# VectorE splits hT and xc ahead of adding h to the convolution's own sums, in odd steps

### What is the reference?

```python
h = relu(layernorm(x))
x = x + adj_norm @ (h @ W0) + b0                       # first layer
h = relu(layernorm(x))                                  # second layer works on h
c = bn2(conv17(relu(bn1(conv1(h)))))
x_conv = relu(c + h)                                    # "xc" in the kernel
x_nmp = exp(-dist(h @ w_se)) @ relu(h @ w_msg + b)      # "nmp"
r, z, n = gates([x_conv, x_nmp] @ w_ih, h @ w_hh)       # GRU cell
x = x + (1 - z) * n + z * h
```

### Which lines change?

In odd steps the two `add_h` calls, and the wait ahead of them, move from ahead of `split_h` and `split_xc` to behind them. Even steps keep their order, and no other engine's list is edited.

```diff
                 if q == 1 and exists(n):
                     join(h - 1, n, 1)
-                if q == 1 and exists(h):
-                    if exists(n):
-                        dve.wait_ge(cr_ready, n + 1)
-                    add_h(h, d, 0)
-                    add_h(h, d, 1)
                 if q == 0 and exists(n):
                     add_shared(h)
                     join(h, n, 0)
                 if exists(h + 1):
                     split_h(h + 1, (d + 1) % 4)
                 if exists(n):
                     split_xc(n)
+                if q == 1 and exists(h):
+                    if exists(n):
+                        dve.wait_ge(cr_ready, n + 1)
+                    add_h(h, d, 0)
+                    add_h(h, d, 1)
                 if exists(h):
                     split_nmp(h, q)
```

### What did one profiled run look like?

How to read it: one execution, slowest core, us unless ns; L and a number is a source line. 1 busy time by engine, 2 the same in 40 slices (tenths; PEclk the granted TensorE clock), 3 DMA queues, 4 the chain that set the end, 5 groups by cost and what they waited for, 6 DMA issues and landing times.

```text
span 384.4 us, 6984 instructions
## 1 busy us (share of the span) xinstructions
PE 363.0 (94%) x2301; PEld 328.2 (85%) x2301; DVE 295.5 (77%) x782; ACT 258.1 (67%) x578; POOL 170.6 (44%) x190
## 2 busy tenths in 40 slices
PE   5858999999999999999999999999999999999997
PEld 5647889897998979898898979898898979888986
DVE  5697888589795879589795879589795879466675
ACT  4678986768596766858597766867687666562342
POOL 3774877346251826337161825437162734131000
PEclk9878999999999999999999999999999999999999
DMA  7612002030030303011030303021030000000001
GB/s 284 199 58 84 0 3 84 0 107 5 13 99 0 111 0 113 1 68 43 0 109 0 109 0 109 0 61 48 2 110 0 29 3 28 2 28 2 27 2 55
DMA packets 9963, 19.16 MB, mean 50 GB/s; under 512 B 1104, under 2 KB 1616, under 8 KB 9808
## 3 DMA queue, kind: packets, MB, share of 16 engines
q1 hardware_dynamic: 9648, 18.36, 14.2%
q10 hardware_dynamic: 288, 0.47, 0.4%
HBM read 14.62 MB, written 4.19 MB: 49 GB/s over the span
## 4 chain that ended last, share of the span: by engine, by line
PE 66%; DVE 18%; issue 5%; ACT 4%; POOL 3%; DMA 2%; SPq 0%; DVEq 0%; ACTq 0%; POOLq 0%
PE psum L430 16%; PE psum L330 8%; PE psum L331 8%; PE psum L332 8%; PE psum L343 7%; PE psum L465 5%; PE psum L377 4%; DVE stretch_b L1036 3%; PE psum L402 3%; DVE kern L1016 3%; POOL rstd L1268 2%; PE psum L353 2%; DVE RES L926 2%; DMA X<-in_x 2%; DVE stats L894 2%
## 5 line engine op out<-in xcount | busy, mean ns | idle before, releaser
L1297 POOL TENSOR_TENSOR c_lo<-c,c_hi 128x512 fp32r<-128x512 f32 x16 | 26.1, 1634 | 98.3 <-DVE k_node L966 98.3
L1253 POOL TENSOR_TENSOR roots<-powers,minus_half 128x8 f32<-128x8 f32 x16 | 30.5, 1907 | 28.1 <-ACT adjT L659 13.7
L1016 DVE TENSOR_TENSOR kern<-kern,adjT 128x512 f32<-128x512 f32 x32 | 37.1, 1200 | 7.3 <-POOL shift L1270 4.2
L1025 DVE TENSOR_TENSOR nmp_lo<-psum,nmp_hi 128x512 fp32r<-128x512 f32 x16 | 11.1, 691 | 38.6 <-ACT nmp_hi L740 38.5
L1305 POOL TENSOR_TENSOR sums_lo<-sums,sums_hi 128x650 fp32r<-128x650 f32 x16 | 26.3, 1645 | 26.0 <-ACT sums_hi L690 26.0
L343 PE MATMUL psum<-adjT,h 128*128 128x256 f32 x128 | 33.6, 409 | 3.7 <-ACT h L665 3.7
L330 PE MATMUL psum<-hT_hi,w_hi 128*128 128x512 f32 (+1 forms) x65 | 28.9, 445 | 4.5 <-DVE hT_lo L933 4.5
L665 ACT ACTIVATE h<-X,shift,scale 128x128 f32<-128x128 f32 x64 | 26.6, 482 | 7.9 <-POOL shift L1259 7.9
L716 ACT ACTIVATE kL<-psum 32x256 fp32r<-32x256 f32 x32 | 12.0, 375 | 29.0 <-PE psum L445 28.6
L343 PEld LDWEIGHTS psum<-adjT,h 128*128 128x128 f32 x128 | 25.2, 208 | 7.2 <-ACT adjT L659 3.9
L465 PE MATMUL psum<-kern,msg 128*128 128x256 f32 x128 | 30.3, 379 | 0.0
(11 more groups left out here) (161 smaller groups left out, 1072.4 us busy)
## 6 DMA issues: line engine op xcount, KB each, us to landing
ADJ<-in_adj SPq DMA_DIRECT2D x32, 256.0 KB, 3.3
X<-in_x SPq DMA_DIRECT2D x15, 256.0 KB, 3.6
out_y<-stretch_a SPq DMA_DIRECT2D x15, 256.0 KB, 2.1
stretch_a<-in_taps SPq DMA_DIRECT2D x1, 1088.0 KB, 7.5
gates_f<-in_gates SPq DMA_DIRECT2D x1, 576.0 KB, 5.0
X<-in_x ACTq DMA_DIRECT2D x1, 256.0 KB, 2.8
out_y<-stretch_a SPq DMA_DIRECT2D x2, 128.0 KB, 1.8
small<-in_small ACTq DMA_DIRECT2D x1, 200.5 KB, 4.2
```

The lines of the kernel that those rows point to most:

```text
L1016: dve.tensor_tensor(edges[:, b], kern[:, b], adjT[d][:, b], ALU.mult).then_inc(edges_ready, 1)
L1253: pool.tensor_tensor(roots0[q][:], powers0[:], minus_half[:], ALU.pow).then_inc(roots0_ready, 1)
L1297: pool.tensor_tensor(c1_lo[:, :, 2 * q:2 * q + 2, 2:2 + QPH], c1[q][:, :, C1PAD:C1PAD + N].rearrange("p b (j f) -> p f b j", f=4), c1_hi[: ...
```

### How long did it take before?

| | |
|---|---|
| median of 3 runs | 386.84 us (384.94 to 387.23) |
| the profiled execution's own time | 386.16 us |
| its span | 384.4 us |
| PE (TensorE matmul) busy | 363.0 us, 94% |
| DVE (VectorE) busy | 295.5 us, 77% |
| ACT (ScalarE) busy | 258.1 us, 67% |
| POOL (GpSimd) busy | 170.6 us, 44% |
| chain that ended last | PE 66%, DVE 18%, issue 5%, ACT 4%, POOL 3%, DMA 2% |

### What did the forecast say?

TensorE was taken to bound the kernel between filling and draining; removing its whole 4.5 us wait on hT_lo over six odd steps gave 386.84 - 4.5 = 382.3 us, 1.2% less, range 380.3 to 384.8.

### Faster or slower?

Change in run time: -1.5%.

The changed kernel takes 380.98 us (median of 6 runs, 379.15 to 381.22) against 386.92 us (6 runs, 384.94 to 387.42): 5.94 us less, a ratio of 0.9846 with a 95% interval of 0.9818 to 0.9874. The profiled execution took 381.13 us, its span 379.3 us.

The account below looks back on a forecast made before the run.

Parts of the forecast that it names:

- That TensorE bounds the kernel around the change: Between filling and draining, TensorE sets the time; in 300 us nearly its only wait is for hT_lo, 4.5 us.
- That hT would be split in time, about 1.4 us early: Odd steps: VectorE's split of hT ends near 223.75 us, about 1.4 us before TensorE comes free at 225.17.
- That the two additions of h fit into VectorE's idle time ahead of the next split, that of nmp: Odd steps: the moved additions, 2.19 us, fill 224.4 to 226.6; nmp_lo could start near 227.5, still behind them.
- The stated way to a slower kernel, the additions outlasting their gap: Additions delay nmp_lo and gate sums; 0.4 us reaches TensorE in each of six steps, about 389 us; slower by over 1%: 0.03.
- That the wait's 4.5 us is what goes: TensorE's whole listed wait for hT_lo, ahead of the z gate's products in six odd steps, goes: 4.5 us.
- "some tenths" of restart: A TensorE restart without a gap may save some tenths of a us more, left within the range.
- The sign that the prediction named for those tenths: The first product after TensorE's wait shows 0.50 us, taken as a hint that a gapless restart may save more.
- That the same work elsewhere might give part back: The same work on all engines could return part of the gain where another operand is ready just in time; unsized.

### Why was the prediction right, and where its size was short?

**The main cause** is that TensorE, the busiest engine, no longer waits in six odd steps for VectorE's split of hT, the operation that reads the transposed h out of PSUM and writes its low part. Before, its wait for that split was listed at 4.5 us in all; with the change it is absent. From TensorE's first message product to its first product with xc, each of those steps now takes 3.11 us instead of 4.13: 1.02 us less, 6.1 us together, beside a measured 5.94 us (386.92 to 380.98, ratio 0.9846, 0.9818 to 0.9874). With the split of hT alone moved ahead of the two additions the kernel took 380.52 us; with the split of xc put ahead of that of hT, both behind the additions, the split of hT came 0.6 us later still and the kernel took 390.11.

**That TensorE bounds the kernel around the change: right.** With the change it is busy for 274.87 of the 275 us from 60 to 335 us, before for 270.52. The rows of before and of after, whose first numbers are the stretch, its length and TensorE's busy time:

```profile
60.00:335.00 275.00, 270.52 (x1746) 246.40 (x1745) 218.05 (x581) 195.62 (x443) 127.38 (x139) 1.00 0.13 44
```

```profile
60.00:335.00 275.00, 274.87 (x1777) 251.91 (x1777) 221.47 (x592) 198.55 (x449) 127.62 (x140) 1.00 0.13 44
```

**That hT would be split in time, about 1.4 us early: right.** It was done 1.27 us before the product that waits for it, and xc_lo 1.99 us before its own. The 1.27 is near the 1.4 partly by luck, as two misses go against each other: the split started 0.2 us sooner than reckoned, since it does not wait for the join of the convolution's sums, and the product that waits for it starts 0.36 us before the modelled end of the messages, from which the 1.4 was counted.

**That the two additions of h fit into VectorE's idle time ahead of the next split, that of nmp: right.** 0.79 us of that idle time is left. With the order of before and the additions cut to 16 of 512 columns the time was 380.89 us, so the full ones cost nothing that the runs resolve where they are now. The stated way to a slower kernel, the additions outlasting their gap, was 0.79 us away from starting.

**That the wait's 4.5 us is what goes: the term that was mis-sized.** The prediction took the sum of the listed waits as the gain and left "some tenths" of restart to the range. Start to start, the step lost 1.02 us and not 0.75, so the term is 6 x 1.02 = 6.1 us, and it is the range that took in the measured time. The sign that the prediction named for those tenths, the 0.50 us shown for the first product after the wait, was not one: with no wait the same product shows 0.58. The listed wait begins where the modelled end of the last matmul lies. In an undisturbed stream the next product starts 0.36 us before that end, and this overlap is lost too, less 0.08 us that the first product of the restarted stream is quicker to its follower. In the step shown this adds up: 0.74 + 0.36 - 0.08 = 1.02. With the split of xc put ahead of that of hT the listed wait was 1.35 us a step, and the step lost the same 0.27 us on top of it. The Trainium skill, "TensorE: Matmul & The Clock Gate", section "Step-by-step: what each phase is for", says that the drain of one matmul overlaps the fill of the next. The trace agrees only in that the next product starts 0.36 us before the modelled end; no run here shows how much of that is drain. The Trainium skill, "Perfetto Trace Analysis", section "Tensor Engine Instruction (MATMUL, LD_WEIGHTS)", says that the profiler estimates a matmul's end. No run here measures the true end, and the 1.02 us, counted from starts, does not depend on it.

**That the same work elsewhere might give part back: it did not.** With the change TensorE has one wait left between 60 and 360 us, 0.7 us on another operand, and it was there before.

One thing is hidden by the profile's listing of the wait under hT_lo: the product held up does not read the new hT. In step h the split is that of pair h + 1, while the z gate's first product reads the hT of pair h - 2; but it writes bank 6 of PSUM, the memory that takes TensorE's results, and there the transposed hT lies until VectorE's split has read it (in the program `ps_hT` and `ps_z` are both `bank[6]`). So the wait is for a bank to be read out. The Trainium skill, "PSUM — Partial Sum Buffer", section "PSUM bank collisions raise a hardware error", asks for semaphores that guard PSUM by bank and quadrant, or more simply by bank. The program guards bank 6 in this way. Giving the z gate another bank was not tried.

### What carries over to other kernels?

Where the bounding engine waits for one operation at the end of another engine's list, look at what stands ahead of that operation and when its result is read; work whose reader comes much later belongs behind it, in the next idle gap. It pays until the operation arrives just in time and nothing beyond: with only one of the two additions moved behind the splits the kernel took 380.43 us, all of the gain. Price a TensorE wait by the starts of the matmuls around it, against an undisturbed step, not by the idle time listed: here 1.02 us a step against 0.75.

### What did the runs show of the hardware that was not expected?

An interruption of TensorE's stream cost 0.27 us more than the listed idle time, at the two waits measured, 0.75 and 1.35 us, alike. And the start, before any changed instruction, is not equal from one execution to the next: the message products of the same early step began at 71.43 us in the profiled execution before and at 72.53 in the one after. In their first 20 us the mean granted clock (the third number from the end) was 0.91 and 0.74, a mix of the two levels of 1.2 and 2.4 GHz, and in the next 20 us 0.83 and 0.91; from 40 to 360 us it was 1.00 in both. The rows of the first 40 us, before:

```profile
0.00:20.00 20.00, 13.29 (x61) 11.44 (x61) 12.12 (x58) 10.82 (x36) 9.91 (x22) 0.91 0.70 244
20.00:40.00 20.00, 14.63 (x83) 12.53 (x84) 17.79 (x64) 16.41 (x35) 13.14 (x13) 0.83 0.17 57
```

and after:

```profile
0.00:20.00 20.00, 13.96 (x52) 12.17 (x53) 12.03 (x58) 10.06 (x34) 9.88 (x22) 0.74 0.71 246
20.00:40.00 20.00, 14.15 (x82) 11.43 (x81) 16.67 (x64) 15.43 (x34) 11.17 (x12) 0.91 0.16 54
```

The mean clock of these 40 us alone does not tell when the step starts. With the split of xc put ahead of that of hT, the first 20 us had 0.83 and the next 0.91, on the mean the 0.87 of before, and the same message products began at 70.12 us, 1.31 us earlier than before. In the three other profiles the two stretches had 0.74 and 0.91, as in the one after, and these products began between 72.25 and 72.43. What sets the start was not tried.
